# A one-core transformer block: the rows of the experts gathered from a table by inverted slots, in place of a scatter into slots

## The chip, the core and the metric

The program runs on one core of a Trainium2 chip. Its engines are TensorE (PE, matrix products; PEld is its weight load), VectorE (DVE), ScalarE (ACT), GpSimd (POOL) and SyncE (SP, which here only starts transfers). Each runs its own list of instructions in order, and they wait for each other on semaphores. Transfers between the core's memory (SBUF) and the chip's main memory (DRAM) run on 16 DMA engines, and are started from SP, ACT or POOL. PSUM, eight banks of 128 x 512 floats, takes the results of TensorE. The metric is the device time of one execution in microseconds.

## What is computed

A layer of attention and a layer of experts, each added to its input, over 2 x 1024 tokens of width 512, in 32-bit floats:

```python
x = L0_attn_hidden_states
x = x + attention(layernorm(x), Wq, Wk, Wv, Wo, bo)   # 16 heads, causal, tanh cap
x = x + experts(layernorm(x), weight, scale, expert_masks, router_w)

# experts(): 32 of them, one for each token
top1_w, top1_idx = max and argmax of softmax(x @ router_w.T)
w_scaled = clip(round(weight / 0.5), -1, 1) * scale[:, None]
out[token] = (x[token] @ (w_scaled * expert_masks[top1_idx]).T) * top1_w
```

## The kernel before

Everything is cut into 128 partitions; the 2048 tokens are 16 tiles of 128 (`TILES`), 8 to a batch (`NT`), and the 32 heads (16 of each batch, `HEADS`) run one after the other. The order on each engine is written out by hand: `steps(h)` lists the steps of head h, `work_through` on each engine does that engine's part of them, and `TAIL` lists what TensorE does after the last head. Matrix products are made in three products of split operands (`product`), the high and low halves of which ScalarE, VectorE and GpSimd prepare.

The products of a head's steps go through two PSUM banks, `work`, in the order of `JOBS`: `bank(i)` waits until the job two before has been read. The scores lie in four banks (`score_ps`) and the context in two (`ctx_ps`).

The layer of experts goes like this. The first batch is ready while the heads of the second run, so its norm, logits, choice of expert (`pick`) and slots (`slots`) are spread over heads 27 to 31 (`EXTRA`). Those of the second batch come after the last head, in two halves of four tiles: the last output products add into `late_rows` (`add_out`), then come statistics, norms, transposes ("r2"), logits ("lg"), their transposes ("lt"), `pick`, ranks within each expert ("rk") and `slots`. A token's slot is its expert times 128 plus its rank.

Then the rows are sorted by expert through DRAM. Each row is 1028 floats: the normed row, its gate, its expert, its token, and the row before the norm. `send_row` (line 1433) has GpSimd scatter the rows of one tile into `rows_d`, a table of 32 x 128 slots which SyncE had cleared during heads 1 to 12 (line 423). The first batch's eight scatters are sent from `early_rows`, a copy that SyncE makes in SBUF (lines 439 and 440); the second batch's eight go from `late_rows`. SyncE waits for all sixteen (`rows_sent`), then loads the 128 slots of each expert into one of six buffers `row_in` (`load_rows`, line 464).

Expert e then takes four steps: TensorE turns its rows (`turn_rows`) into `ctx_ps`, ScalarE copies them to `row_t`, TensorE multiplies them by the masked weight (`multiply`, line 697, eight instructions) into one of four banks, and VectorE adds gate times product to the row (`add_y`). GpSimd scatters the result to the output by token (line 1463). VectorE makes the masked weight three experts ahead (`apply_mask`, line 1210): 128 x 2048 products of a mask, 1 MB each, with the folded weight `weight_t`, both in SBUF. TensorE's order is `turn_rows(e+1)`, `multiply(e)`. There are 18 mask buffers, freed in five groups (`free`); SyncE starts their loads between its other transfers (line 386), and the other 14 masks one by one as `y_done` frees a buffer. The weight itself is rounded, clipped and scaled in four steps of VectorE: three straight after the last head (lines 1201 to 1205) and the product with the scale between the two halves of the tail (line 1239).

SyncE's loop over the experts loads a row buffer and a mask in turn:

```python
sp.wait_ge(rows_sent[1], 16 * NT)
for e in range(ROW_BUFS):
    load_rows(e)
load_masks(2)
for e in range(E):
    if e + ROW_BUFS < E:
        load_rows(e + ROW_BUFS)
    if loaded[0] < E:
        load_masks(1)
```

## Time and profile before

| | us |
|---|---|
| median of 3 runs | 1223.76 (1223.28 to 1223.92) |
| the profiled execution | 1224.74 |
| its span, first to last instruction | 1222.8 |
| PE busy | 1118.8 (91%) |
| DVE busy | 940.3 (77%) |
| POOL busy | 848.2 (69%) |
| ACT busy | 651.6 (53%) |
| DMA | 124.64 MB moved, 102 GB/s over the span |

Times in the rows below are microseconds from the start of the span. Shares of busy time are means over stages with different limits, so the stages are read one by one: the heads to about 1025, the tail with the ranks to 1062, a stretch in which rows are sorted, and the experts from 1085 to 1213. A releaser in square brackets is what ended an engine's idle time before an instruction, with that time ahead of it. DMA shares are of the 16 DMA engines. The granted clock (PEclk) is 1.00 at 2.4 GHz and 0.50 at 1.2 GHz.

### The profile page before, as it was taken

How to read it: one execution, taken by the hardware profiler on the slowest of the kernel's cores; microseconds unless marked ns; L12 is line 12 of the kernel's file. 1: busy time of each engine (PE TensorE's matmuls, PEld its weight loads, DVE VectorE, ACT ScalarE, POOL GpSimd, SP SyncE). 2: the span in 40 equal slices, each digit the busy share in tenths (PEclk: the TensorE clock that was granted, in tenths of full speed). 3: DMA queues.
4: the chain of work that ended last, by engine and by line, in shares of the span. 5: the costliest groups of instructions: out<-in, count | busy, mean ns of one | idle time of the engine just before them, and what ended most of it. 6: DMA issues, size and time to landing. Idle time of an engine off the chain costs nothing. (4 is left out here: it accounts for less than half of the span.)

```text
span 1222.8 us, 15881 instructions
## 1 busy us (share of the span) xinstructions
PE 1118.8 (91%) x5519; PEld 890.7 (73%) x5519; DVE 940.3 (77%) x1262; ACT 651.6 (53%) x865; POOL 848.2 (69%) x822
## 2 busy tenths in 40 slices
PE   4979999999999998899999999999999987459996
PEld 3868888888888886788888888888787765124443
DVE  7668888885888996758888888589886689457773
ACT  3366666664665676555666666466576553212110
POOL 3398887785878885678888778687786546315553
PEclk9989999999999998999999999999999989769998
DMA  5022224314133200010200001100100029989951
GB/s 190 18 86 87 96 87 143 109 26 155 51 127 110 84 21 18 18 29 16 100 27 18 26 18 27 36 9 18 35 18 10 9 78 372 394 345 418 404 198 46
DMA packets 34255, 124.64 MB, mean 102 GB/s; under 512 B 5239, under 2 KB 5623, under 8 KB 29184
## 3 DMA queue, kind: packets, MB, share of 16 engines
q1 hardware_dynamic: 29168, 110.93, 25.6%
q0 software_dynamic: 4864, 12.63, 2.8%
q8 instruction: 45, 0.74, 0.3%
q14 instruction: 34, 0.28, 0.1%
q10 hardware_dynamic: 144, 0.07, 0.0%
HBM read 106.77 MB, written 44.17 MB: 123 GB/s over the span
## 5 line engine op out<-in xcount | busy, mean ns | idle before, releaser
L1344 POOL TENSOR_TENSOR psums<-psums,probs 128x512 f32<-128x512 f32 (+3 forms) x256 | 264.9, 1035 | 77.1 <-ACT probs L751 62.7
L748 ACT ACTIVATE probs<-probs 128x1024 f32<-128x1024 f32 (+1 forms) x160 | 155.9, 974 | 182.9 <-DVE probs L983 182.2
L989 DVE TENSOR_TENSOR p_lo<-probs,p_hi 128x1024 fp32r<-128x1024 f32 (+1 forms) x160 | 191.9, 1199 | 25.2 <-ACT p_hi L761 24.6
L1030 DVE SCALAR_TENSOR_TENSOR acc<-work,rinv,acc 128x512 f32<-128x512 f32 x248 | 179.7, 745 | 32.8 <-PE work L496 32.1
L761 ACT ACTIVATE p_hi<-probs 128x1024 fp32r<-128x1024 f32 (+1 forms) x160 | 155.0, 969 | 70.7 <-POOL probs L1334 52.0
L751 ACT ACTIVATE probs<-probs 128x1024 f32<-128x1024 f32 (+1 forms) x160 | 156.2, 976 | 5.2
L494 PE MATMUL work<-xt_hi,w_hi 128*128 128x512 f32 x320 | 130.2, 407 | 8.4 <-DVE xt_lo L1011 5.5
L494 PE MATMUL ctx_ps<-p_hi,v_hi 128*128 128x512 f32 (+3 forms) x384 | 131.5, 342 | 6.6 <-DVE p_lo L989 6.3
L494 PE MATMUL work<-wo_hi,ctx_hi 128*128 128x512 f32 x256 | 112.7, 440 | 23.3 <-DVE acc L1030 8.5
L494 PE MATMUL score_ps<-q_hi,k_hi 128*128 128x512 f32 (+3 forms) x384 | 133.6, 348 | 0.3 <-POOL k_lo L1322 0.3
L495 PE MATMUL ctx_ps<-p_lo,v_hi 128*128 128x512 f32 (+3 forms) x384 | 133.7, 348 | 0.0
L496 PE MATMUL score_ps<-q_hi,k_lo 128*128 128x512 f32 (+3 forms) x384 | 133.6, 348 | 0.0
L495 PE MATMUL score_ps<-q_lo,k_hi 128*128 128x512 f32 (+3 forms) x384 | 133.6, 348 | 0.0
L496 PE MATMUL ctx_ps<-p_hi,v_lo 128*128 128x512 f32 (+3 forms) x384 | 133.4, 347 | 0.0
L495 PE MATMUL work<-xt_lo,w_hi 128*128 128x512 f32 x320 | 126.6, 396 | 0.0
L496 PE MATMUL work<-xt_hi,w_lo 128*128 128x512 f32 x320 | 126.4, 395 | 0.0
L1463 POOL DMA_INDIRECT out_dram<-y,out_idx x32 | 65.5, 2048 | 83.8 <-ACT out_idx L894 47.6
L983 DVE SCALAR_TENSOR_TENSOR probs<-far,slopes,score_ps 128x512 f32<-128x512 f32 x128 | 89.9, 744 | 38.7 <-PE score_ps L496 36.8
L983 DVE SCALAR_TENSOR_TENSOR probs<-near,slopes,score_ps 128x1024 f32<-128x1024 f32 (+1 forms) x96 | 105.2, 1096 | 14.8 <-PE score_ps L496 12.7
L697 PE MATMUL score_ps<-mask,row_t 128*128 128x512 f32 x256 | 116.3, 598 | 0.0
L1330 POOL TENSOR_SCALAR_AFFINE_SELECT probs<-probs 128x256 f32<-128x256 f32 x96 | 41.9, 437 | 94.4 <-ACT probs L751 94.4
L1311 POOL TENSOR_TENSOR rope_a<-rope_a,rope_b 128x512 f32<-128x512 f32 x76 | 102.9, 1354 | 2.4 <-DVE rope_b L961 2.2
(151 smaller groups left out, 2444.0 us busy)
## 6 DMA issues: line engine op xcount, KB each, us to landing
mask<-masks_dram SPq DMA_DIRECT2D x32, 1024.0 KB, 15.4
rows_scratch<-empty_rows_dram SPq DMA_DIRECT2D x12, 2056.0 KB, 8.5
row_in<-rows_scratch SPq DMA_DIRECT2D x32, 514.0 KB, 8.3
w_in<-w_dram SPq DMA_DIRECT2D x45, 256.0 KB, 2.7
wo_in<-wo_dram SPq DMA_DIRECT2D x32, 256.0 KB, 2.7
early_rows<-acc SPq DMA_DIRECT2D x1, 2064.0 KB, 9.7
acc<-x_dram SPq DMA_DIRECT2D x8, 256.0 KB, 5.3
acc<-x_dram SPq DMA_DIRECT2D x1, 2048.0 KB, 8.4
```

The source lines that it names most:

```text
L494: mm(dst, lh, rh, start=first, stop=False, skip_group_check=skip)
L495: mm(dst, lh, rl, start=False, stop=False, skip_group_check=skip)
L496: return mm(dst, ll, rh, start=False, stop=last, skip_group_check=skip)
L697: last = mm(y_ps[e % Y_BANKS], row_t[:, e % 2, c * P:(c + 1) * P], mask[e % n_masks][:, c * D:(c + 1) * D], start=c == 0, stop=c == DC - 1)
L748: f(probs[:, s, 0:w_], probs[:, s, 0:w_], ACT.Tanh, scale=1.0 / (TANH_CAP * DH ** 0.5)).then_inc(tanhed, 1)
L751: f(probs[:, s, 0:w_], probs[:, s, 0:w_], ACT.Exp, scale=TANH_CAP).then_inc(exped, 1)
L761: f(p_hi[:, c % S_SLOTS, 0:w_], probs[:, c % P_SLOTS, 0:w_], ACT.Copy).then_inc(p_split_hi, 1)
L983: last = v.scalar_tensor_tensor(out=dst, in0=reach, scalar=slope, in1=src, op0=ALU.mult, op1=ALU.add)
L989: v.tensor_tensor(p_lo[:, s, 0:w_], probs[:, c % P_SLOTS, 0:w_], p_hi[:, s, 0:w_].bitcast(F32), ALU.subtract).then_inc(p_split_lo, 1)
L1030: v.scalar_tensor_tensor(out=to, in0=work[:, i % 2, :], scalar=rinv[:, t:t + 1], in1=tile, op0=ALU.mult, op1=ALU.add).then_inc(bank_read, 1)
L1311: p.tensor_tensor(rope_a[:, j % 2, :], rope_a[:, j % 2, :], rope_b[:, j % 2, :], ALU.add).then_inc(rope_sum, 1)
L1344: p.tensor_tensor(sums, sums, a, ALU.add).then_inc(p_added, 1)
```

## The change

Rows are no longer scattered into slots. `rows_d` becomes a table in the order of the tokens, 1024 floats to a row (the normed row and the row before the norm), with 128 spare rows of zeros, which are cleared once at the start. Plain transfers fill it: SyncE stores the first batch during heads 17 and 29, ScalarE the second batch's two halves in the tail. A slot's token and gate are found by inverting the ranks with matrix products: for every tile, `match_slot` (128 tokens x 128 ranks, one where the token has that rank) times `match_value` (128 tokens x 64: token number and gate at the token's expert). Summed over the 16 tiles in PSUM this gives 128 ranks x 32 experts of tokens and of gates, which VectorE writes to `slot_token` and `slot_gate`. GpSimd then gathers each expert's 128 rows by `slot_token`, six ahead, and uses the same list for the scatter of the results.

Sizes, buffers and the tail's order:

```diff
+ROW = 2 * D
-SLOTS = E * P
...
+        + [(HEADS, "rk", 1), (HEADS, "lg", 3), (HEADS, "lt", 3), (HEADS, "mt", 0), (HEADS, "mt", 1), (HEADS, "rk", 2),
+           (HEADS, "mt", 2)])
...
-ROW_BUFS, Y_BANKS, Y_BUFS = 6, 4, 4
+ROW_BUFS, Y_BANKS, Y_BUFS = 6, 2, 4
...
+        match_value = at(place[0], "match_value", [P, TILES, 2, E])
         row_t = sb("row_t", [P, 2, D])
+        match_slot = at(place[0], "match_slot", [P, TILES, P])
...
-        free = [[e0 + 8192 * i for i in range(3)], [base, base + 8192], [after, after + 8192, second, second + 8192],
-                [early_at + 8192 * i for i in range(4)], [e1 + 8192], [e2 + 8192 * i for i in range(4)]]
+        free = [[e0 + 8192 * i for i in range(7)], [base, base + 8192], [after, after + 8192, second, second + 8192],
+                [e1 + 8192] + [e2 + 8192 * i for i in range(4)]]
...
-        y_ps = [score_ps[:, i // 2, i % 2 * 512:(i % 2 + 1) * 512] for i in range(Y_BANKS)]
+        weight_ps = score_ps[:, :, :].rearrange("p a n -> p (a n)")
+        match_ps, total_ps = ctx_ps[:, 1, 0:2 * E], ctx_ps[:, 0, 0:E]
...
+        table = rows_d[0:B * T].rearrange("(t p) n -> p t n", p=P)
```

SyncE: the clearing, the copy of the first batch's rows and the row loads are gone, and the mask loads are released in another order.

```diff
-                if 1 <= h <= (SLOTS + B * T) // CLEARED:
-                    some = slice((h - 1) * CLEARED, h * CLEARED)
-                    sp.dma_start(rows_d[some], empty_rows).then_inc(rows_cleared, 16)
...
-                    sp.dma_start(x1_token_rows, acc[:, 0:NT, 0:D]).then_inc(x1_stored, 16)
+                    sp.dma_start(table[:, 0:NT, D:ROW], acc[:, 0:NT, :]).then_inc(x1_stored, 16)
...
+                if h == L2_HEAD + 1:
+                    sp.wait_ge(l2_normed, NT)
+                    sp.dma_start(table[:, 0:NT, 0:D], acc[:, 0:NT, :]).then_inc(early_stored, 16)
...
-            sp.wait_ge(route, ROUTED[1])
-            sp.dma_start(early_rows[:, :, 0:ACC], acc[:, 0:NT, :]).then_inc(acc_copied, 16)
-            sp.dma_start(early_rows[:, :, X1:ROW], x1_token_rows).then_inc(early_in, 16)
...
             load_masks(len(free[0]))
-            sp.wait_ge(acc_copied, 16)
+            sp.wait_ge(early_stored, 16)
+            sp.wait_ge(bank_filled, JOB[LOGITS_JOB[1]] + 1)
             load_masks(len(free[1]))
+            sp.wait_ge(bank_filled, JOB[(HEADS, "out", 0)] + 1)
+            sp.dma_start(scale_t[:, :], scale).then_inc(scale_in, 16)
             sp.wait_ge(bank_read, EMPTIED[JOB[(HEADS, "out", NT - 1)]])
-            sp.dma_start(scale_t[:, :], scale).then_inc(scale_in, 16)
             load_masks(len(free[2]))
-            sp.wait_ge(rows_sent[0], 16 * NT)
+            sp.wait_ge(bank_filled, JOB[LOGITS_JOB[3]] + 1)
+            sp.wait_ge(late_stored, 32)
+            sp.wait_ge(row_landed[1], 16)
             load_masks(len(free[3]))
-            sp.wait_ge(bank_filled, JOB[LOGITS_JOB[3]] + 1)
-            load_masks(len(free[4]))
...
-            sp.wait_ge(rows_sent[1], 16 * NT)
-            for e in range(ROW_BUFS):
-                load_rows(e)
-            load_masks(2)
-            for e in range(E):
-                if e + ROW_BUFS < E:
-                    load_rows(e + ROW_BUFS)
-                if loaded[0] < E:
-                    load_masks(1)
+            load_masks(E - n_masks)
```

TensorE: the inversion; the results of the experts go to the two `work` banks.

```diff
+            def match(part):
+                first, n = ((0, NT), (NT, 4), (NT + 4, 4))[part]
+                if part < 2:
+                    pe.wait_ge(matched_pool, 2 * part + 2)
+                pe.wait_ge(matched_dve, 4 if part == 2 else 1)
+                for t in range(first, first + n):
+                    last = mm(match_ps, match_slot[:, t, :], match_value[:, t, :, :].rearrange("p a e -> p (a e)"),
+                              start=t == 0, stop=t == TILES - 1, skip_group_check=True)
                 if part == 2:
...
+                    last.then_inc(slots_matched, 1)
+                    for t in range(NT, TILES):
+                        mm(total_ps, ones_bf[:, :], one_hot[:, t, :], start=t == NT, stop=False, skip_group_check=True)
+                    mm(total_ps, ones_bf[:, :], hot_before[:, :], start=False, stop=True, skip_group_check=True
+                       ).then_inc(counted, 1)
...
-                    last = mm(y_ps[e % Y_BANKS], row_t[:, e % 2, c * P:(c + 1) * P],
+                    last = mm(work[:, e % Y_BANKS, :], row_t[:, e % 2, c * P:(c + 1) * P],
```

ScalarE: the stores of the second batch's rows. It no longer copies the token list of each expert (line 894).

```diff
+            act.wait_ge(l2_normed, NT + 4)
+            nc.scalar.dma_start(table[:, NT:NT + 4, :], late_rows[:, 0:4, :]).then_inc(late_stored, 16)
             act.wait_ge(ln_step, STEPS_3[1])
             for a in (4, 6):
...
+            act.wait_ge(l2_normed, NT + 6)
+            act.wait_ge(l2_normed_dve, 2)
+            nc.scalar.dma_start(table[:, NT + 4:TILES, :], late_rows[:, 4:NT, :]).then_inc(late_stored, 16)
             keep_logits(2)
```

VectorE, in `slots`, for each half:

```diff
                 step(v.tensor_reduce(top[:, tiles], rest, AX.X, ALU.add))
-                step(v.reciprocal(rows[:, :, GATE], top[:, tiles]))
-                step(v.tensor_copy(rows[:, :, EXPERT], m))
+                step(v.reciprocal(gate[:, own], top[:, tiles]))
+                if part == 2:
+                    for j, what in enumerate((tokens, gate)):
+                        v.tensor_tensor(match_value[:, own, j, :], one_hot[:, own, :], over_experts(what[:, own], n),
+                                        ALU.mult).then_inc(matched_dve, 1)
                 dve.wait_ge(bank_filled, i + 1)
-                if part == 2:
-                    step(v.tensor_copy(counts[:, :], work[:, i % 2, n * E:(n + 1) * E]))
...
-                step(v.tensor_reduce(number, found, AX.X, ALU.add))
-                step(v.tensor_tensor(own, own, number, ALU.add))
-                step(v.tensor_tensor(away, past_, own, ALU.subtract))
-                step(v.scalar_tensor_tensor(out=away, in0=number, scalar=float(P), in1=away, op0=ALU.is_ge,
-                                            op1=ALU.mult))
-                step(v.tensor_tensor(slot_i[:, batch * NT + t0:batch * NT + t0 + n], own, away, ALU.add))
+                step(v.tensor_reduce(number[:, own], found, AX.X, ALU.add))
...
+                if part:
+                    own, n = (slice(0, NT + 4), NT + 4) if part == 1 else (own, n)
+                    v.tensor_tensor(match_slot[:, own, :],
+                                    number[:, own].rearrange("p (t a) -> p t a", a=1).to_broadcast([P, n, P]),
+                                    slot_ids[:, :].rearrange("p (a s) -> p a s", a=1).to_broadcast([P, n, P]),
+                                    ALU.is_equal).then_inc(matched_dve, 1)
```

VectorE, after the last head: the low half of the last output weight moves here from GpSimd; the weight's steps move behind the norms, and the folded weight is written to the four score banks, from where `apply_mask` reads it.

```diff
-            dve.wait_ge(weight_in, 16)
-            v.tensor_scalar(weight_t[:, :], weight_t[:, :], 2.0, 1.0, ALU.mult, ALU.min).then_inc(weight_step, 1)
...
-            v.tensor_scalar(weight_t[:, :], weight_t[:, :], ROUND, None, ALU.subtract).then_inc(weight_step, 1)
+            dve.wait_ge(wo_split_hi, HEADS)
+            v.tensor_tensor(wo_lo[:, :], wo_in[:, :], wo_hi[:, :].bitcast(F32), ALU.subtract).then_inc(wo_split_last, 1)
...
             for t in (5, 7):
-                norm(late_rows[:, t, 0:D], late_rows[:, t, X1:ROW], 3, t, l2_normed_dve)
+                norm(late_rows[:, t, 0:D], late_rows[:, t, D:ROW], 3, t, l2_normed_dve)
+            dve.wait_ge(weight_in, 16)
+            v.tensor_scalar(weight_t[:, :], weight_t[:, :], 2.0, 1.0, ALU.mult, ALU.min).then_inc(weight_step, 1)
...
+            v.scalar_tensor_tensor(out=weight_ps.rearrange("p (c n) -> p c n", c=DC),
+                                   in0=weight_t[:, :].rearrange("p (c n) -> p c n", c=DC), scalar=ROUND,
+                                   in1=scale_t[:, :].rearrange("p (a n) -> p a n", a=1).to_broadcast([P, DC, D]),
+                                   op0=ALU.subtract, op1=ALU.mult).then_inc(weight_step, 1)
...
-            w3 = weight_t[:, :].rearrange("p (c n) -> p c n", c=DC)
-            v.tensor_tensor(w3, w3, scale_t[:, :].rearrange("p (a n) -> p a n", a=1).to_broadcast([P, DC, D]), ALU.mult
-                            ).then_inc(weight_step, 1)
...
+            dve.wait_ge(slots_matched, 1)
+            v.scalar_tensor_tensor(out=slot_token[:, :], in0=match_ps[:, 0:E], scalar=float(NO_TOKEN),
+                                   in1=spare[:, :].to_broadcast([P, E]), op0=ALU.add, op1=ALU.min).then_inc(placed, 1)
+            v.tensor_copy(slot_gate[:, :], match_ps[:, E:2 * E]).then_inc(placed, 1)
...
-            dve.wait_ge(rows_sent[1], 16 * NT)
```

GpSimd:

```diff
-            split_wo(HEADS - 1)
...
-            for t in range(6):
-                send_row(t)
...
+            match(0)
             root(3, STEPS_3[0] - 4, slice(0, 4))
...
             root(3, STEPS_3[1] - 4, slice(4, NT))
...
+            match(1)
+            def gather(e):
+                if e >= ROW_BUFS:
+                    pool.wait_ge(y_added, e - ROW_BUFS + 1)
+                i = e % ROW_BUFS
+                p.indirect_dma_start(row_in[i][:, :], None, rows_d,
+                                     bass.IndirectOffsetOnAxis(ap=slot_token[:, e:e + 1], axis=0)
+                                     ).then_inc(row_landed[i], 16)
...
+            pool.wait_ge(late_stored, 32)
+            pool.wait_ge(placed, 1)
+            for e in range(ROW_BUFS):
+                gather(e)
             for e in range(E):
                 j = e % Y_BUFS
-                pool.wait_ge(idx_set, e + 1)
                 pool.wait_ge(y_added, e + 1)
-                p.indirect_dma_start(out_rows, bass.IndirectOffsetOnAxis(ap=out_idx[j][:, :], axis=0), y[j][:, :],
+                p.indirect_dma_start(out_rows, bass.IndirectOffsetOnAxis(ap=slot_token[:, e:e + 1], axis=0), y[j][:, :],
                                      None, bounds_check=B * T - 1, oob_is_err=False).then_inc(y_out[j], 16)
+                if e + ROW_BUFS < E:
+                    gather(e + ROW_BUFS)
```

## Rows read from the trace of the kernel before

**Rows 1.** Windows: each engine's busy us (and count), then PEclk, DMA share, GB/s.
```profile
1060.00:1080.00 20.00, 0.00 (x0) 0.00 (x0) 1.25 (x8) 0.00 (x0) 4.07 (x5) 0.50 0.90 367
1110.00:1120.00 10.00, 10.00 (x34) 4.99 (x33) 7.43 (x6) 2.20 (x5) 5.05 (x3) 1.00 1.02 419
```
**Rows 2.** Chain that ended last: start, us, engine and what; the last part.
```profile
1065.47 15.08 DMA rows_scratch<-late_rows,slot_i
1080.93 4.49 DMA row_in<-rows_scratch
1085.46 1.11 PE ctx_ps L505 x4
1086.57 4.74 PE score_ps L697 x8
1091.32 0.44 PE ctx_ps L505 x4
1091.75 3.44 PE score_ps L697 x8
...
1154.09 16.65 DMA row_in<-rows_scratch
...
1213.20 0.76 DVE y L1255
```
**Rows 3.** Timeline of the tail: start, us, engine, line, operation [idle before, releaser].
```profile
1047.98 0.29 DVE L1049 COPY expo<-work 128x128 f32<-128x128 f32 x1 [5.09 <-PE work L599]
...
1055.69 0.29 DVE L1049 COPY expo<-work 128x128 f32<-128x128 f32 x1
...
1058.13 0.23 PE L615 MATMUL work<-one_hot,earlier_bf 128*128 128x128 bf16 x1 [2.47 <-DVE one_hot L1065]
...
1059.50 0.29 DVE L1085 TENSOR_TENSOR picked<-work,one_hot 128x128 f32<-128x128 f32 x1
...
1060.73 0.16 DVE L1093 TENSOR_TENSOR slot_i<-slot_parts 128x4 uint32<-128x4 f32 x1
...
1061.70 0.95 POOL L1435 DMA_INDIRECT rows_scratch<-late_rows,slot_i  x1 [1.44 <-DVE overflow_i L1247]
```
**Rows 4.** Chain again: eight sums of probabilities, 16 instructions, in two heads.
```profile
972.20 1.68 PE work L561 x16
...
1022.60 2.12 PE work L561 x16
```
**Rows 5.** DMA issues: tile, queue, count, KB each, median us from issue to landing.
```profile
x_token_scratch<-acc SPq DMA_DIRECT2D x1, 2048.0 KB, 8.1
rows_scratch<-late_rows,slot_i POOLq DMA_INDIRECT x8, 13.7
```
**Rows 6.** The tile out_dram: landing of its 32 scatters.
```profile
DMA to landing us min/median/max: 2.6/7.8/8.7
```
**Rows 7.** Timeline of POOL near the end: two scatters of results.
```profile
1199.76 2.20 POOL L1463 DMA_INDIRECT out_dram<-y,out_idx  x1 [1.67 <-ACT out_idx L894]
...
1203.63 0.98 POOL L1463 DMA_INDIRECT out_dram<-y,out_idx  x1 [1.67 <-ACT out_idx L894]
```
**Rows 8.** Groups by line, 1000 to 1223: count, busy us, mean ns, idle before.
```profile
L1210 DVE TENSOR_TENSOR mask<-mask,weight_t 128x2048 f32<-128x2048 f32 x32 | 72.8, 2282 | 19.1 <-DMA rows_scratch<-late_rows,slot_i 19.1
L1255 DVE SCALAR_TENSOR_TENSOR y<-score_ps,row_in 128x512 f32<-128x512 f32 x32 | 24.0, 750 | 38.9 <-PE score_ps L697 38.9
```
**Rows 9.** Timeline, two of the weight's steps after the last head.
```profile
1020.20 2.03 DVE L1201 TENSOR_SCALAR weight_t<-weight_t 128x2048 f32<-128x2048 f32 x1
...
1022.26 1.36 DVE L1203 TENSOR_SCALAR weight_t<-weight_t 128x2048 f32<-128x2048 f32 x1
```
**Rows 10.** Timeline of SP after the last output tile.
```profile
1037.86 2.09 SPq L386 DMA_DIRECT2D mask<-masks_dram  x4
```
**Rows 11.** Timeline of head 31: the slots of the first batch and PE's wait.
```profile
1000.48 0.73 DVE L1081 COPY acc<-lowest 128x8 f32<-128x8 f32 x1
...
1001.81 0.77 PE L494 MATMUL work<-wo_hi,ctx_hi 128*128 128x512 f32 x1 [2.10 <-DVE picked L1085]
```

More of the change, by code:

```diff
@@ L602, in rank @@
             def rank(i, part):
-                first, n = ((0, NT), (0, 4), (4, 4))[part]
+                first, n = ((0, NT), (NT, 4), (NT + 4, 4))[part]
                 pe.wait_ge(route, HOT[part])
@@ L616, in rank @@
                           skip_group_check=True)
-                for t in range(first):
-                    last = add(one_hot[:, t:t + 1, :], 0, n)
+                for t in range(first % NT):
+                    last = add(one_hot[:, first - 1 - t:first - t, :], 0, n)
                 for t in range(n - 1):
@@ L622, in rank @@
                     last = add(hot_before[:, :].rearrange("p (a e) -> p a e", a=1), 0, n)
-                if part == 2:
-                    total = dst[:, n * E:(n + 1) * E]
-                    mm(total, ones_bf[:, :], hot_before[:, :], start=True, stop=False, skip_group_check=True)
-                    for t in range(NT):
-                        last = mm(total, ones_bf[:, :], one_hot[:, t, :], start=False, stop=t == NT - 1,
-                                  skip_group_check=True)
-                last.then_inc(bank_filled, 1)
+                last.then_inc(bank_filled, 1)
+            def match(part):
+                first, n = ((0, NT), (NT, 4), (NT + 4, 4))[part]
+                if part < 2:
[4 more added lines that the diff above has]
+                              start=t == 0, stop=t == TILES - 1, skip_group_check=True)
+                if part == 2:
+                    last.then_inc(slots_matched, 1)
[3 more added lines that the diff above has]
+                       ).then_inc(counted, 1)
             def work_through(h, todo):
@@ L661, in work_through @@
                         rank(i, n)
+                    elif kind == "mt":
+                        match(n)
             pe.wait_ge(ident_in_place, 16)
@@ L716, in _ @@
                         for c in range(DC):
-                            last = mm(y_ps[0], row_t[:, 0, c * P:(c + 1) * P], mask[0][:, c * D:(c + 1) * D],
+                            last = mm(work[:, 0, :], row_t[:, 0, c * P:(c + 1) * P], mask[0][:, c * D:(c + 1) * D],
                                       start=c == 0, stop=c == DC - 1)
@@ L871, in _ @@
             work_through(HEADS, steps(HEADS))
-            tail = {job[1:]: JOB[job] for job in TAIL}
+            tail = {job[1:]: JOB[job] for job in TAIL if job in JOB}
             act.wait_ge(ln_step, STEPS_3[0])
@@ L1070, in slots @@
             def slots(part, i, t0, n, batch):
-                tiles = slice(t0, t0 + n)
+                tiles, own = slice(t0, t0 + n), slice(batch * NT + t0, batch * NT + t0 + n)
                 found, rest = picked[:, tiles, :], logits_x[:, tiles, :]
-                m = lowest[:, batch * NT + t0:batch * NT + t0 + n]
-                past_ = past[:, batch * NT + t0:batch * NT + t0 + n]
-                rows = acc[:, tiles, :] if batch == 0 else late_rows[:, tiles, :]
-                number, own, away = (slot_parts[:, j, tiles] for j in (0, 3, 2))
@@ L1438, in _, with match @@
-            pool.wait_ge(rows_cleared, 16 * ((SLOTS + B * T) // CLEARED))
-            pool.wait_ge(route, ROUTED[1])
-            pool.wait_ge(acc_copied, 16)
-            pool.wait_ge(early_in, 16)
-            for t in range(6):
-                send_row(t)
+            def match(part):
+                first, n = ((0, NT), (NT, 4))[part]
+                own = slice(first, first + n)
+                pool.wait_ge(route, ROUTED[part + 1])
+                for j, what in enumerate((tokens, gate)):
+                    p.tensor_tensor(match_value[:, own, j, :], one_hot[:, own, :],
+                                    what[:, own].rearrange("p (t a) -> p t a", a=1).to_broadcast([P, n, E]), ALU.mult
+                                    ).then_inc(matched_pool, 1)
@@ L1451, in _ @@
-            for part in range(2):
-                pool.wait_ge(l2_normed, NT + 4 + 2 * part)
-                if part:
-                    pool.wait_ge(l2_normed_dve, 2)
-                pool.wait_ge(route, ROUTED[part + 2])
-                for t in range(4):
-                    send_row(NT + 4 * part + t)
+            match(1)
[6 more added lines that the diff above has]
+                                     ).then_inc(row_landed[i], 16)
```

192 lines of the change are left out of this document (87 added, 105 removed).

## The prediction

> **What bounds the kernel now.** I read the windows first, to find a stage in which no engine works. From 1060 to 1080 TensorE is idle and the DMA engines move 367 GB/s, while from 1110 to 1120 TensorE is busy all the time [rows 1]. The chain of waits says what the first stretch is: the last scatter of rows takes 15.08 us to land, the first loads of `row_in` 4.49 us, and the first product starts at 1086.57 [rows 2]. After that TensorE sets the pace: 0.44 us of transposes and 3.44 us of products, 3.87 us from one expert to the next. The first takes 4.74, as the granted clock was at 0.50 while it idled [rows 1, 2]. So 4.74 + 30 x 3.87 + 3.44 = 124.3 us of work fill 126.6 us (1086.57 to 1213.20); the other 2.3 are waits for late row loads, such as the one that took 16.65 us [rows 2]. From there to the end are 9.6 us more (1213.20 to 1222.8), which the change doesn't touch.
>
> So the end moves by as much as the first product moves, and by the stalls in between.
>
> **The first product.** I follow the tail from the last logits, with times of the trace before.
> - Before: the second half's one-hot releases the ranks at 1058.13, VectorE reads them at 1059.50, slots are ready at 60.73 + 0.16 = 1060.89, and GpSimd starts at 1061.70, 0.81 later [rows 3].
> - TensorE now has twelve inversion products (`mt` 0 and 1) between the logits, which VectorE reads at 1055.69, and the ranks [rows 3]. Nothing like them is in the trace; the nearest rows are sums of probabilities, two instructions each on a stationary tile of the same 128 x 128 floats, eight of them in 1.68 to 2.12 us [rows 4]. That is 0.21 to 0.265 us each, 2.5 to 3.2 for twelve. They end at 1058.2 to 1058.9, so the ranks are late by 0.1 to 0.8. I take 0.1, as the clock is high right after the logits.
> - VectorE's list for the second half loses a step of 128 x 4 ahead of the ranks, a copy of the expert and the copy of the counts, and gains two products of 128 x 128. At 0.29 each [rows 3] these and the later ranks make the read of the ranks start at about 1059.3.
> - From there: product and reduction, 2 x 0.32 with their gaps; `match_slot` on 512 columns, 0.68 (a quarter of 2.28 [rows 8] is 0.57, and a fixed part comes on top); four products, 0.95, at 0.21 to 0.265; the read into `slot_token`, 0.2; GpSimd's start, 0.8. Sum 3.3: the first gather starts at 1062.6, up to 1063.9 if each term takes its upper end.
> - A gather takes 0.95 us of GpSimd, and the next follows 0.3 later, as the scatters did. It moves 512 KB, which at 419 GB/s [rows 1] is 1.25 us, behind the 2.6 us that the quickest output scatter took from issue to landing [rows 6]: 3.9 us. The second expert's rows land at 1062.6 + 1.25 + 3.9 = 1067.7, and with the same 1.11 of cold transposes the first product starts at 1068.8, against 1086.57: **17.8 us earlier**. The lower end for a landing is the same; the upper is the 13.7 of the scatters in a crowded queue [rows 5]. I take the quiet price, as by then the masks that were released are in (next).
>
> **What hides the second batch's stores.** Two transfers of 2048 KB start on ScalarE behind its norms, and the gathers wait for both. Ahead of them are the four masks that the last output tile releases at 1037.86 [rows 10]. These 8.4 MB at 419 GB/s take 20 us: 1058. A store of this size took 8.1 us alone [rows 5], some 2 of it latency, so 1058 to 1060. The cover is 2.5 us or more; if it fails the gathers start up to 3 us later. On ScalarE, the norms of tiles 12 and 14 and the copy of the logits are queued behind the two issues (SyncE's took 0.5 each [rows 10]); the logits that VectorE reads at 1047.98 come behind 5.09 us of idle time [rows 3], most of it TensorE's. I charge nothing, at most 0.5 each.
>
> **The weight.** Its steps leave the stretch behind the last head: 1.36 to 2.03 us each [rows 9]. They go into the 5.09 us of idle time [rows 3]. Two of 1.36 and one like a masked product, 2.28 [rows 8], make 5.0: it fits, with nothing over. If GpSimd's match products collide with them, up to 1.3 us are late, and with them the first half's one-hot and the ranks, ahead of the last logits on TensorE. Where they were, VectorE has only the low half of the last output weight to make, about 0.7; the sums of probabilities at 1022.60 [rows 4], the last reciprocal and the output tiles come about **0.5 us earlier**.
>
> **Head 31.** TensorE waits 2.10 us for a bank that VectorE reads late, behind a copy of 0.73 us that goes [rows 11]. **0.8 us earlier**; up to 2 more if the shorter wait keeps the clock up, and nothing if other waits take its place. The clearing of the slots (heads 1 to 12) lay beside other work, and I count it as nothing.
>
> **The stalls.** Gathers are on GpSimd's queue, so row loads no longer stand behind masks in SyncE's. Rows for expert e+6 are issued after `add_y(e)`: 0.8 us to start GpSimd, 1.0 for the output scatter, 0.3 between, then the gather; they are needed 14.7 us after that `add_y` (four experts at 3.87, less `add_y`). That leaves 12.6 us for the landing. Output scatters landed in 7.8 us while masks streamed, and late row scatters, four times as big and queued behind each other, in 13.7 [rows 5, 6]. I take 9 to 10: no stall, **2.3 us gained**.
>
> GpSimd's price for a scatter was 2.20 us where a masked product ran on VectorE and 0.98 where none did [rows 7]. By the Trainium skill (SBUF — State Buffer, Who interferes with whom) a VectorE instruction with two SBUF inputs contends with GpSimd's reads, and one with a single SBUF input doesn't; with the weight in PSUM the price should then be 0.98. If it stays 2.20, scatter and gather take 2.20 + 0.30 + 0.95 = 3.45 us of GpSimd, still under 3.87, and the room for a landing falls to 11.4. A masked product that reads PSUM may cost more or less than 2.28; with 0.75 for `add_y` [rows 8] VectorE has 0.8 us over in 3.87. Two result banks in place of four cost nothing: `add_y` is done within 1 us of the product, and the bank is wanted 3.87 later.
>
> **Sum.** 17.8 + 2.3 + 0.5 + 0.8 = 21.4. The profiled execution took 1224.74 (span 1222.8), so 1203.3; the median of the runs lies 0.98 below it: **1202.4 us**.
>
> **The rivals.**
> - *The queue crowds* (0.20). While masks stream, one expert asks for 1024 KB of mask, 512 of rows and about 128 of results, 1.70 MB. At 419 GB/s [rows 1] that is 4.07 us, 0.2 more than TensorE needs. In the kernel before, this showed only as loads that landed later and later, up to 16.65 us [rows 2]; for it: gathers may wait as much in their own queue. For some 18 experts that is 0.2 x 18 = 3.6 us, and with the 2.3 of stalls back and a slower start 1206 to 1211. Against it: five more masks wait ready at the start, and masks have 14 experts of slack. The Trainium skill (DMA: Bandwidth & Descriptors, Issuing engines are not separate DMA queues) says that transfers of all issuers run on the same 16 engines; by that rule another queue buys no bandwidth, and this rival's 1207 would be the time.
> - *The gathers don't land quickly* (0.07). The change then doesn't do what it says: if the first two take the scatters' 13.7 us [rows 5], or the stores hold them as long, the first product comes at about 1078.6, and the time is 1212; up to 1218 with stalls.
> - *Slower* (0.04). Six buffers allow five experts in 6.7 us plus the landing (2.1 to the issue, 0.44, 3.44 and 0.75 around it). To lose 21.4 us over some 18 experts, each must take 5.06 us, a landing of 18.6 us all through; the loss begins at 12.6, with 0.2 us an expert for each microsecond more. No row shows more than 16.65 [rows 2], and that in a queue with the masks.
> - *More in head 31* (0.07): the clock stays up there, 1198 to 1200.
>
> **How the numbers follow.** Forecast 0.60, 1199 to 1206; crowded queue 0.20; late first gathers 0.07; slower 0.04; more in head 31 0.07; no change, for two errors that cancel, 0.02. For 8 in 10 the range takes the forecast with the upper ends of the inversion, the stores and the weight, and most of the crowded queue: 1198.5 to 1210.5. About 0.2% (2.4 us) is what a measurement of this kernel can tell from no change. Faster 0.94, same 0.02, slower 0.04.
>
> **What the profile after would show.** The first gather of POOL at about 1061 (1062.6 less the 1.3 gained before it), the first product 1.25 + 3.9 + 1.1 behind it, near 1067.5; experts 3.87 apart with no idle time for `row_in`; output scatters of 0.98 us; VectorE's idle time ahead of the logits nearly gone; PE's wait in head 31 near 1.3. I am wrong if gathers land in more than 12.6 us, if GpSimd waits for the stores, or if TensorE is late for the ranks by more than 1 us.

## The result and the profile after

The changed kernel takes **1217.64 us** (median of 5 runs, 1216.84 to 1219.56) against 1223.76 before: ratio 0.9955, 95% interval 0.9938 to 0.9973. It is faster, as forecast, but by 6 us and not by 21; 1217.64 lies outside the range of 1198.5 to 1210.5. The profiled execution took 1219.42 us, its span is 1217.5.

The chain of waits of the changed kernel, from the last choice of expert on (start, us, what):

```profile
1059.93 1.12 PE ctx_ps L620 x8
1061.08 0.19 DVE slot_token L1245
...
1062.24 1.19 POOL row_in L1458
...
1063.74 5.26 DMA row_in<-rows_scratch,slot_token
1069.04 1.12 PE ctx_ps L491 x4
1070.16 4.46 PE work L699 x8
...
1086.68 3.45 PE work L699 x8
1090.15 0.76 DVE y L1262
...
1091.74 1.02 POOL out_dram L1472
1093.06 16.76 DMA row_in<-rows_scratch,slot_token
1109.87 0.66 PE ctx_ps L491 x4
1110.53 3.45 PE work L699 x8
...
1116.91 20.19 DMA row_in<-rows_scratch,slot_token
1137.14 0.66 PE ctx_ps L491 x4
...
1206.67 0.76 DVE y L1262
```

The first half of this is what was forecast: no scatter that lands in 15.08 us [rows 2], and a first product at 1070.16 instead of 1086.57 (1067.5 was forecast). The second half is new. Two gathers take 16.76 and 20.19 us to land, and TensorE waits for both. The windows of the same kernel show it (columns as in [rows 1]):

```profile
1080.00:1100.00 20.00, 19.51 (x61) 9.47 (x60) 15.36 (x11) 2.99 (x5) 10.40 (x11) 1.00 1.02 417
1100.00:1120.00 20.00, 14.71 (x42) 6.25 (x40) 9.78 (x8) 1.80 (x3) 7.43 (x8) 1.00 1.02 416
1120.00:1140.00 20.00, 15.13 (x46) 7.14 (x47) 11.68 (x8) 2.39 (x4) 7.12 (x8) 1.00 0.98 388
1140.00:1160.00 20.00, 20.00 (x62) 9.70 (x61) 14.72 (x10) 2.98 (x5) 10.09 (x11) 1.00 0.71 247
```

From 1100 to 1140 TensorE is busy for 30 of 40 us while the DMA engines are full; from 1140 on, with only the last mask still to land (at 1145.8), the experts are 3.87 us apart again. What the engines carry in that time, by queue (packets, MB, share of 16 engines; q1 is SyncE's queue, which here holds masks alone, q0 is GpSimd's, with gathers and results):

```profile
DMA packets 1644, 8.32 MB, mean 416 GB/s; under 512 B 340, under 2 KB 340, under 8 KB 916
q1 hardware_dynamic: 821, 5.96, 72.1%
q0 software_dynamic: 823, 2.35, 29.7%
row_in<-rows_scratch,slot_token POOLq DMA_INDIRECT x4, 21.0
```

This is the stretch from 1100 to 1120. The two queues move the same number of packets, 821 and 823, and since a mask packet averages 7.3 KB and one of GpSimd's 2.9 KB, masks get 72% of the engines. GpSimd's queue is left with 117 GB/s, and an expert needs 0.655 MB from it (512 KB of rows, some 64 results of 2 KB): 5.6 us where TensorE needs 3.87. The masks are not needed yet: 13 are in when the first rows land, five more are issued at that moment, and one more for each product. The landings of the first later gathers, before TensorE stalls, show the same price: 9.5, 11.3 and 13.0 us from the start of the gather, 1.8 us more for each expert, as 5.6 is over 3.87.

I measure stalls in every run in one way: from VectorE's read of the first product to its read of the last, less 119.6 (30 x 3.87 + 3.44, which the runs without stalls reach). Before it is 2.2 us (the prediction had 2.3), in the changed kernel 12.4.

### The profile page after: what moved, and what is told of

Its sections match the earlier page's. It is cut to its first block and busy times, and to the rows that moved or that the text cites. A ratio compares the mean times of both kernels' runs of the same rounds, so it can differ in the third digit from the quotient of the medians.

```text
span 1217.5 us, 15824 instructions
## 1 busy us (share of the span) xinstructions
PE 1124.3 (92%) x5551; PEld 895.1 (74%) x5551; DVE 939.2 (77%) x1250; ACT 646.8 (53%) x833; POOL 829.2 (68%) x839
## 5 line engine op out<-in xcount | busy, mean ns | idle before, releaser
L699 PE MATMUL work<-mask,row_t 128*128 128x512 f32 x256 | 116.1, 597 | 0.0
L481 PE MATMUL work<-wo_lo,ctx_hi 128*128 128x512 f32 x256 | 102.1, 399 | 0.0
```

Of the source, the lines that this page charges most:

```text
L481: mm(dst, lh, rl, start=False, stop=False, skip_group_check=skip)
L699: last = mm(work[:, e % Y_BANKS, :], row_t[:, e % 2, c * P:(c + 1) * P], mask[e % n_masks][:, c * D:(c + 1) * D], start=c == 0, stop=c == ...
```

## Experiments

Ratios are to the kernel before in the same series (medians 1223.2 to 1224.2). The stalls were the miss, so the first three runs change only the loading of masks. I call *theory A* that queues take turns packet by packet; B that gathers are slow beside any mask; C that only the sum of bytes counts, whoever is first, as in the prediction's rival.

**Masks by need.**

```diff
-            load_masks(len(free[3]))
-            load_masks(E - n_masks)
+            for k in range(E - 13):
+                if k:
+                    sp.wait_ge(y_done, k * 4 // 3)
+                load_masks(1)
```

> The changed kernel, but the 19 masks that are still to come once the first rows have landed are issued at three for every four experts, by need, instead of five at once and then one for each free buffer. Theory A, turns: DMA engines take packets of the masks' queue and of GpSimd's queue in turn (between 1100 and 1120 the trace of the changed kernel has 821 packets of masks, 7.3 KB each, beside 823 of rows and results), so masks that nobody needs yet take 72% of the engines' time and the 0.655 MB of one expert's rows and results take 5.7 us instead of 3.87. Then the 12.1 us of idle TensorE between the first product and the last go, gathers land in under 9 us, and the median is near 1205.6 (1204 to 1208). Theory B, the gathers: a gather beside any mask is slow in itself (16.8 us median while masks stream); then masks stream for longer here, to about expert 26, and the stalls stay at 10 us or more, 1215 to 1220.

1206.68 us (1204.98 to 1208.26), ratio 0.9853 (0.9831 to 0.9874). No stall is left, gathers land in 9.2 us median. In the stretch from 1100 to 1120 its queues show:

```profile
q1 hardware_dynamic: 538, 3.88, 47.4%
q0 software_dynamic: 1161, 3.45, 47.0%
```

So B falls: masks stream beside gathers until 1160 and beyond, and nothing waits. A holds, and C doesn't speak against it, as this pace asks for fewer bytes an expert.

**One mask for each product**, without the five at once: as above with `k` in place of `k * 4 // 3`.

> The changed kernel, but without the five masks issued at once: from the first rows on, one mask for each finished product, 13 experts ahead of need. Theory A, turns: the backlog is gone, but one expert still asks for 1.05 MB of mask and 0.655 MB of rows and results, 1.70 MB, which at 417 GB/s is 4.09 us, 0.22 more than TensorE needs; over 19 masks that is 4 us, less what six row buffers cover. Median 1207 to 1210. Theory B, slow gathers: as many masks stream beside as many gathers, so 1215 to 1220. Theory C, the sum of bytes alone (the rival of the prediction, 0.2 us an expert, whoever is first): the bytes up to the last mask are the same as in the changed kernel, so about 12 us of stalls remain, 1215 to 1219.

1216.06 us (1214.08 to 1217.47): a miss for A's number (1207 to 1210), and as C said. The stalls are 9.7 us, so the five masks at once explain only 2.7 of the 12.4. The windows and queues from 1100 to 1120:

```profile
1100.00:1120.00 20.00, 17.77 (x57) 8.50 (x56) 13.08 (x10) 2.45 (x5) 8.14 (x9) 1.00 0.96 382
```

```profile
q1 hardware_dynamic: 639, 4.68, 58.1%
q0 software_dynamic: 978, 2.95, 37.9%
mask<-masks_dram SPq DMA_DIRECT2D x5, 1024.0 KB, 8.1
row_in<-rows_scratch,slot_token POOLq DMA_INDIRECT x5, 14.7
```

I had put an expert's 1.70 MB at 417 GB/s, 4.09 us. In this stretch the engines move 382, which makes 4.46, and that is the pace: by its chain five products take 22.4 us (1081.23 to 1103.60), 4.47 each. 0.6 us over 3.87 for some 16 experts is the 9.7. Why they move less stays open: the engines' share is 0.96 here where it was 1.02 in the changed kernel, so part of it is time in which some of them stood idle while gathers were still under way. Note who waits: a mask that is needed 13 experts later lands in 8.1 us, the rows that TensorE needs in 14.7.

**Masks in halves.** A and C differ most where the bytes and the rule of issue stay and only the packets change (VectorE waits for 32 steps of a mask's semaphore where it waited for 16):

```diff
-                sp.dma_start(mask[e % n_masks][:, :], masks[e]).then_inc(mask_in[e % n_masks], 16)
+                for c in (slice(0, 1024), slice(1024, 2048)):
+                    sp.dma_start(mask[e % n_masks][:, c], masks[e][:, c]).then_inc(mask_in[e % n_masks], 16)
```

> The changed kernel, but each mask is loaded in two transfers of half the columns, so its packets are half as long (4 KB, the length of a gathered row); when they are issued stays as it was, and the bytes too. Theory A, turns packet by packet: an expert's 236 packets of rows and results then let 236 x 3.7 KB of masks pass instead of 236 x 7.3; with their own 0.655 MB that is 1.53 MB or 3.66 us, under the 3.87 of TensorE: nearly no stall, median 1205 to 1208. Theory B (slow gathers) and theory C (sum of bytes): nothing about the bytes has changed, 1215 to 1219.

1205.98 us (1202.51 to 1207.55), ratio 0.9856 (0.9836 to 0.9875), no stall. From 1100 to 1120:

```profile
q1 hardware_dynamic: 1326, 4.84, 59.9%
q0 software_dynamic: 1143, 3.41, 43.0%
row_in<-rows_scratch,slot_token POOLq DMA_INDIRECT x6, 7.7
```

A mask packet is now 3.65 KB, GpSimd's share rises from 30% to 43%, and rows land in 7.7 us. The same masks, issued by the same rule, now do no harm. C falls, and with it the explanation of 1216 by bytes alone: the sum counts only where the masks are served before they are needed.

**Rows in a queue of their own, in the kernel before.** If a second queue is what costs, it should show there too:

```diff
                 keep_rows(e)
                 set_index(e)
+                if 2 <= e < E - ROW_BUFS + 2:
+                    n = e - 2
+                    act.wait_ge(y_added, n + 1)
+                    act.wait_ge(idx_set, n + 1)
+                    nc.scalar.dma_start(row_in[n % ROW_BUFS][:, :], rows_d[(n + ROW_BUFS) * P:(n + ROW_BUFS + 1) * P]
+                                        ).then_inc(row_landed[n % ROW_BUFS], 16)
```

SyncE's loop over the experts becomes `load_masks(E - loaded[0])`.

> The kernel before, with the row loads of experts 6 to 31 started from ScalarE (behind the copy of the rows two experts on) instead of SyncE; the masks stay in SyncE's queue, one for each freed buffer, and no longer wait behind row loads there. Same bytes, same packets. Theory A, turns between queues: the rows lose the order that one shared queue gave them; an expert's 1.05 MB of mask at 407 GB/s and 0.655 MB of rows and results at 352 (the rates that the shares of the run with one mask each give) ask for 4.44 us of the engines, so for the 12 masks that remain after the first rows the stalls grow from 2.3 us to 5 to 8: 1226 to 1230 against 1223.9. The prediction's reasoning, that rows gain by not standing behind masks: the 2.3 us go, 1221.5.

1224.57 us (median of 10), ratio 1.0008 (0.9995 to 1.0022): no change, neither the loss that I expected nor the gain of the prediction's reasoning. From 1090 to 1130 rows land in 9.0 us while masks are backed up to 19.6; later ones take up to 15.4, and the stalls are 2.9 us against 2.2. In that stretch, q10 being ScalarE's queue:

```profile
q1 hardware_dynamic: 1934, 12.21, 73.4%
q10 hardware_dynamic: 988, 3.64, 22.5%
q0 software_dynamic: 559, 0.82, 5.5%
```

My sum had used rates and not turns (and 18 masks were still to come, not 12). I read it so: here results have GpSimd's queue to themselves, so a row packet waits for one mask packet and not also for the results ahead of it: an expert's 0.526 MB are some 143 packets (988 for 3.64 MB). In the changed kernel rows and results stand in one line of some 230 (823 for 2.35 MB, so for 0.655), and each lets 7.3 KB of masks pass. The landings bear this out. A row load has about as much room here as a gather has there, 12 to 13 us while masks stream, but its landing grows by only 0.5 us from one expert to the next (8.9 us, and 12.6 seven experts later) where the changed kernel's grows by 1.8. If the length of the line is what counts, taking the results out of that line must help the changed kernel, though bytes are added:

**Results by plain stores from ScalarE's queue.**

```diff
-                pool.wait_ge(y_added, e + 1)
-                p.indirect_dma_start(out_rows, bass.IndirectOffsetOnAxis(ap=slot_token[:, e:e + 1], axis=0), y[j][:, :],
-                                     None, bounds_check=B * T - 1, oob_is_err=False).then_inc(y_out[j], 16)
...
+            def store(n):
+                act.wait_ge(y_added, n + 1)
+                nc.scalar.dma_start(out_rows[n % TILES * P:(n % TILES + 1) * P], y[n % Y_BUFS][:, :]
+                                    ).then_inc(y_out[n % Y_BUFS], 16)
...
                 keep_rows(e)
+                if e > 1:
+                    store(e - 2)
...
```

Whole tiles of results are stored, and not at their tokens: the kernel leaves that part of the computation out. The last two stores follow the loop.

> The changed kernel, but the results leave by plain stores of 128 whole rows from ScalarE's queue instead of scatters on GpSimd's; the rows are not put at their tokens, so that part of the computation is left out. GpSimd's queue then holds gathers alone, 128 packets an expert instead of 236, and the bytes of an expert rise, since empty slots are stored too: 1.05 + 0.52 + 0.26 = 1.84 MB. Theory A, turns counted in packets of one queue (which the run with rows in ScalarE's queue now asks for, as it showed no stall): each gathered packet lets at most one mask packet of 7.3 KB and one result of 2 KB pass, 128 x 13.4 KB = 1.72 MB or 4.1 us an expert at the worst, 3.5 where no result stands in line; stalls of 0 to 4.5 us in place of 12.1, landings under 13 us, 1205.5 to 1210. Theory C, the sum of bytes: 1.84 MB at 417 GB/s are 4.4 us an expert, so stalls as before or more, 1217 to 1220.

1204.58 us (1203.49 to 1205.58), ratio 0.984 (0.981 to 0.9871). Stalls of 3.9 us, within A's 0 to 4.5; gathers still reach 16.9 us at the longest, where under 13 was expected. The median is just below A's range because another 3.9 us go at the end of the span, where no scatter is left (see the end, below). From 1100 to 1120:

```profile
DMA packets 1991, 8.42 MB, mean 421 GB/s; under 512 B 229, under 2 KB 229, under 8 KB 1406
q1 hardware_dynamic: 665, 4.79, 57.1%
q0 software_dynamic: 665, 2.43, 29.9%
q10 hardware_dynamic: 661, 1.19, 15.6%
```

Three queues with work in line move 665, 665 and 661 packets: turns, one packet each, whatever their length. More bytes than in the changed kernel, and a third of its stalls.

The line is not all that changed, though. Without the scatter ahead of it a gather starts 0.27 us behind `add_y` instead of 2.16, so there is 1.9 us more room for its landing, and in the next run 1.2 us less room goes with 4.3 us more of stalls. How much of the 8.5 us belongs to the room is not shown. The landings speak for the line by themselves: from gather to gather they grow by 0.5 us here before anything stalls (11.3, 11.8, 12.3, 12.8, 13.3), against 1.8 in the changed kernel, so the line serves an expert in 4.4 us instead of 5.6.

**The weight in SBUF.** The prediction had taken GpSimd's lower price from PSUM:

```diff
-                v.tensor_tensor(mask[e % n_masks][:, :], mask[e % n_masks][:, :], weight_ps, ALU.mult
+                v.tensor_tensor(mask[e % n_masks][:, :], mask[e % n_masks][:, :], weight_t[:, :], ALU.mult
```

(The weight's last step writes `weight_t` in place.)

> The changed kernel, but the folded weight is kept in SBUF, in place, instead of PSUM, so the masked product reads two SBUF tiles again. If two SBUF inputs are what made GpSimd's scatters of the kernel before take 2.20 us, scatters and gathers beside a masked product take about 2.2 us here, against 1.02 and 0.97 in the changed kernel, and the masked product stays at 2.28. The time stays within 0.3% of 1217.6, since while masks stream the queue sets the pace and after that 3.45 us of GpSimd are under 3.87. If something else of the change made the scatters cheap, they stay at 1.02.

1228.07 us in its one profiled execution, against 1219.42 in that of the changed kernel. The scatters and the first gather:

```profile
1063.59 3.23 POOL L1458 DMA_INDIRECT row_in<-rows_scratch,slot_token  x1 [8.08 <-DVE slot_gate L1247]
...
1084.46 2.25 POOL L1472 DMA_INDIRECT out_dram<-y,slot_token  x1 [0.34 <-issue]
1087.01 0.97 POOL L1458 DMA_INDIRECT row_in<-rows_scratch,slot_token  x1 [0.30 <-issue]
```

The mechanism is as predicted: 2.25 us beside a masked product, which took 2.28 with either place of the weight. The price is not: I had held that GpSimd's time doesn't count as long as it is under 3.87. It does in two places. The first gather, beside masked products, takes 3.23 us instead of 1.19, and from its start to the read of the first product pass 15.4 us instead of 12.4. And each later gather is issued 1.2 us later in a loop that is already late: stalls 16.7 instead of 12.4. Together 7.3 us; the other 1.4 were there at head 15 already (below).

**The weight's first two steps back behind the last head:**

```diff
+            v.tensor_scalar(weight_t[:, :], weight_t[:, :], 2.0, 1.0, ALU.mult, ALU.min).then_inc(weight_step, 1)
+            dve.wait_ge(weight_step, 1)
+            v.tensor_scalar(weight_t[:, :], weight_t[:, :], -1.0, ROUND, ALU.max, ALU.add).then_inc(weight_step, 1)
             work_through(HEADS, steps(HEADS)[:LAG + 1])
...
```

(The same lines go from behind the norms.)

> The changed kernel, but the first two steps of the weight are back where the kernel before had them, on VectorE behind the last head's operands. The interval from the last sums of probabilities to the read of the second half's logits was 33.09 us before and 31.71 in the changed kernel. If the moved steps are what gave it, it goes back to 32.5 to 33.1 here (two steps of 1.2 to 2.0 us, less 2.35 us of idle time of VectorE there, and TensorE's clock falling again); if the split of the output weight or something else gave it, it stays at 31.7.

31.79 us, as without the edit: the steps did not give the 1.4 us (1217.93 us in its one execution). A gain of some tenths can't be excluded, as the interval isn't a steady one: 33.09 in the trace before, but 30.91 in the run with rows in their own queue, which has the same tail, and 30.65 or 31.7 in the others.

**The first product.** Three runs on top of the halves. In the first, the second expert's transposes stand in the middle of the first product, and two of the four masks behind the last output tile wait for the second batch's stores:

```diff
...
+                    if e == 0 and c == 1:
+                        turn_rows(1)
...
```

> The changed kernel with masks in halves, and two things for the first product: two of the four masks behind the last output tile wait until the second batch's stores have landed, and the transposes of the second expert's rows go into the middle of the first product instead of ahead of it. The first product then needs one gather, not two: in the run with halves the second one let TensorE wait 1.44 us more and its cold transposes took 1.12. So 2 us earlier between the first gather and the first product, 6.0 instead of 8.0 us from the start of the first gather; no stall elsewhere; 1204 against 1206. If the second gather only shows up as a wait inside the first product, 1206.

1205.17 us (1202.46 to 1207.14), but from the first gather to the read of the first product 14.4 us, two more and not two fewer. The first product begins earlier, 7.2 us behind the gather instead of 7.8, but at the lower clock, and keeps it for longer (granted 0.50 from 1065 to 1070, 0.66 from 1070 to 1075). The next run adds products that are thrown away:

```diff
+            for i in range(5):
+                mm(work[:, 1, :], ident[:, :], scale_t[:, :], start=True, stop=True)
             turn_rows(0)
```

> As the run before, with five products of 128 x 512 on a table that is there, thrown away, while TensorE waits for the first rows (about 5.3 us of work at the lower clock). If the lower granted clock at the first product is what idle time costs (4.46 us against 3.44, transposes 1.1 against 0.44), the first product and transposes are 1.5 us shorter: 1202.5. If the work is too little to raise the clock, or ends too early, nothing: 1204; if it ends after the first rows land, 1 us worse.

1204.21 us (1202.19 to 1205.79), ratio 0.9833 (0.9808 to 0.9858), 11.3 us from the gather to the read. TensorE's timeline:

```profile
1059.37 6.81 PE L709 MATMUL work<-scale_t,ident 128*128 128x512 f32 x10
1066.28 0.66 PE L493 MATMUL ctx_ps<-ident,row_in 128*128 128x128 f32 x4
```

The transposes take 0.66 instead of 1.1: the clock is up when the rows come. With four such products, and the transposes and the masks where they were:

> The changed kernel with masks in halves and four thrown-away products of 128 x 512 while TensorE waits for the first rows, with nothing else changed. From the start of the first gather to the read of the first product it took 12.4 us in the changed kernel, 12.35 with halves, 11.3 in the run with five such products, where they ended after the rows had landed and the second transposes stood inside the first product. Here 10.3 to 10.8 if the clock is up by then, so 1.5 to 2 us under the run with halves: about 1204; if four are too few, 12.3 and 1206.

1205.97 us (1205.69 to 1206.96), 11.05 us from the gather to the read: 1.3 us gained in the trace, less than the 1.5 to 2 expected, as the second gather now ends last. In the medians the four versions with halves (1204.2 to 1206.0) can't be told apart; any of them is some 18 us faster than the kernel before and 12 faster than the changed one.

## Why the prediction missed

By its own steps, in the two profiled executions (21.4 us forecast, 1224.74 - 1219.42 = 5.3 measured).

- **The first gather: right.** From the read of the second half's logits I had 6.9 us (1055.69 to 1062.6), the trace has 7.0 (1055.20 to 1062.24). The twelve inversion products took 2.89 us (2.5 to 3.2 forecast) and the ranks began 0.25 behind the one-hot; VectorE didn't wait for them.
- **Its landing: 1.4 us short.** The second gather took 5.26 us from the start of its instruction, where I had 3.9; it is 5.0 to 5.8 in every run. Once the masks are in, the changed kernel's gathers take 4.2 to 4.4 from their start, so 0.4 is the quiet price itself; the rest comes with the gather just ahead, by a mechanism that no run here isolates.
- **The stores: right,** with less cover than it seemed. They landed in 14.7 to 17.2 us, before the slots were ready. In the run with halves, whose tail ran 5 us earlier, the chain goes through the second store, which landed 0.4 us after the slots were there.
- **The weight:** the steps fit into VectorE's idle time (4.75 us of work, 0.74 left ahead of the logits), as forecast. The 0.5 us that I credited behind the last head isn't seen: that stretch took as long with two of the steps back there.
- **Head 31: the rival came true.** TensorE waits 1.26 instead of 2.10, the 0.8 forecast, and the granted clock from 1000 to 1010 is 0.83 instead of 0.66; the wait before is in [rows 11]. From the sums of head 30 to those of the last head pass 22.28 to 22.58 us in every run of the changed kernel and its variants, 24.73 and 24.69 in the two that have the old slots: 2.4 us gained, of which I forecast 0.8 and gave the rest a chance of 0.07.
- **The stalls: the step that failed.** "That leaves 12.6 us for the landing" was right: by the chain, five experts wait for a product, its read, a scatter, the gather and the transposes, 5 x 3.87 = 19.36 = 7.07 + 12.3. "I take 9 to 10: no stall" was wrong: 16.8 and 20.2. I took that landing from scatters of the kernel before. There GpSimd's queue held an expert's results alone while masks streamed, and rows and masks stood in one queue, in the order in which they were wanted; I held leaving that queue for a gain. It was the loss: 12.4 us instead of none. The rival *the queue crowds* had the right place and the wrong size. It counted bytes, 0.2 us an expert for 18 experts, where turns gave GpSimd's line 0.117 MB/us and cost 1.7 us an expert while masks stood in line. My argument against it, five more masks ready and 14 experts of slack, spoke for it.
- **GpSimd's price: right** in size and cause (1.02 beside a masked product that reads PSUM, and 2.28 for that product as before), wrong in that it would cost nothing if it stayed: the 1.2 us less of room, which I named, went with stalls.
- **The end: 1.2 us** that I had left out. From the read of the last product to the end of the span are 10.8 to 10.9 us in every run of the changed kernel with scatters, 9.6 before. The difference is in a DRAIN instruction that closes GpSimd's list (before, changed, plain stores):

```profile
L182 POOLq DRAIN  x1: 3991/3991/3991, 1218.6 to 1218.6; - x1
L181 POOLq DRAIN  x1: 5296/5296/5296, 1212.0 to 1212.0; - x1
L181 POOLq DRAIN  x1: 2682/2682/2682, 1198.8 to 1198.8; - x1
```

  GpSimd has issued 48, 64 and 32 indirect transfers by then, so it is 0.08 us for each in all three. The run with plain stores takes nothing but 32 scatters out of GpSimd's list; that gathers count the same is inferred from the three counts.
- **Chance: 3.65 us.** See the last section. How much of it is in the medians, which lie 6.1 us apart, no trace shows.

From 21.4: 0.8 less ahead of the logits (2.4 in head 31 and, in this trace, 1.4 behind it and 0.3 elsewhere, instead of 1.3; and 3.65 lost by chance), 0.1 up to the gather, 1.4 up to the first read, 12.4 of stalls, 1.2 at the end, leave 5.5, beside the 5.3 measured.

Two rules of the Trainium skill bear on this. Its page DMA: Bandwidth & Descriptors (Queues, rings and completion order) says that each DMA engine goes round the queues that have work and takes a packet from each before it switches. The counts above agree with turns, 821 to 823 and 665 to 665 to 661; where a queue runs empty at times they differ, as 538 to 1161. The page puts a packet at some 9 to 17 descriptors. Here rows of half the length halved the packets that the profile counts and took the masks' share from 72% to 60%, so the packet's length by the trace is what to reckon with. The Trainium skill's page SBUF — State Buffer (Who interferes with whom) says that a VectorE instruction with two SBUF inputs contends with GpSimd's reads of SBUF, and one with a single SBUF input doesn't. The run with the weight in SBUF agrees: a scatter took 2.25 us beside a masked product with two SBUF inputs, 1.02 beside one with one.

## What to carry to other kernels

Moving a transfer into another queue doesn't free it from what it stood behind: it gives up the order of one queue for turns by packet, so count packets in each line, and their lengths, before bytes. A prefetch that runs far ahead of its need is then paid for by the transfers that are needed now; pace it by need, or cut its packets to the length of theirs. And a landing time read from a trace holds for the queue it was read in: ask what will stand beside it after the change.

## What I had not expected of the hardware

**The clock differs between executions of the same code.** From the sums of probabilities of head 13 to those of head 15 no kernel here differs from another in its steps, yet the twelve traces have 83.40 us (before), 87.05 (changed), then 87.06, 84.54, 82.52, 87.06, 87.05, 83.32, 83.47, 84.60, 83.41 and 87.07 (in the order masks by need, one each, halves, weight in SBUF, rows in their own queue, second transposes, five products, steps back, plain stores, four products). In the trace before, TensorE comes out of a wait of 1.65 us in head 14 at full clock:

```profile
503.67 0.47 PE L494 MATMUL work<-wo_hi,ctx_hi 128*128 128x512 f32 x1 [1.65 <-issue]
```

```profile
503.00:508.00 5.00, 4.33 (x19) 3.63 (x20) 2.86 (x5) 2.52 (x3) 4.81 (x5) 1.00 0.18 52
536.00:540.00 4.00, 4.00 (x36) 4.00 (x34) 2.38 (x4) 2.78 (x7) 3.84 (x5) 1.00 0.11 41
```

and in that of the changed kernel, after the same wait, at half of it (1.2 GHz), and again at 536:

```profile
503.25 0.77 PE L480 MATMUL work<-wo_hi,ctx_hi 128*128 128x512 f32 x1 [1.64 <-issue]
```

```profile
503.00:508.00 5.00, 4.75 (x11) 3.80 (x12) 2.56 (x4) 2.11 (x3) 4.42 (x5) 0.50 0.16 52
536.00:540.00 4.00, 3.42 (x17) 3.42 (x18) 1.23 (x1) 2.76 (x5) 3.76 (x6) 0.57 0.23 66
```

That is 3.65 us against the changed kernel in this pair of traces, which no step of the change explains. A difference of 2 us between two single traces of this kernel says nothing until it is located; the medians and their intervals do.

**What GpSimd's 1.2 us are worth** depends on the loop and not on its busy time: under 3.87 us in all, they went with 7.3 more in one execution.
